# Output projection centred by a column of row sums, and two chunks of the first expert unit in plain fp32

## The edit

`wo` gets a 513th column per chunk, its sum over the 512 outputs, made by ScalarE as it copies `wo` onto itself. The second half of the value product (`FIRST`) is done first and carries that column, so the row mean of the product comes out with it, and ScalarE subtracts it as the rows leave PSUM. `hb` (the residual with the bias) is centred by VectorE ahead of time. So the residual comes out as `x2` at once, `h2` as a buffer is gone, and `h2` is remade later as `x2` plus its mean. The variance comes from a square with a sum on ScalarE in place of the batch statistics on VectorE.

In unit 0, chunks 2 and 3 are not split: TensorE multiplies the loaded weights by a plain fp32 copy of `x2` transposed (`x2T_f`), once per chunk and half. Unit 0 is loaded in two transfers; the load of unit 4 into its buffer also waits for those products. The products of zeros (`keep_busy`) around the transposes are gone. `split_lo` of the third chunk of unit 1 and later ones move within VectorE's list.

```diff
-        wo = sb("wo", [P, DC, D])
+        wo = sb("wo", [P, DC, D + 1])
...
+        LATER, FIRST = 0, 1
+        wide_cols = [slice(0, HW), slice(HW, D + 1)]
+        vo_bank = [ps_acc[:, 0:HW], ps_gu[:, 3, 0:HW + 1]]
+        att_bank = [ps_gu[:, 3, 0:HW], ps_x[:, 0:HW + 1]]
+        minus_vo_mean = vo[:, D:D + 1]
+
+
+        SPLIT_0 = DC // 2
+        x2T_f = vo[:, HW:D].rearrange("p (c v) -> p c v", v=P)
...
+                if u == 0:
+
+                    edge = SPLIT_0 * 2 * HALF
+                    sp.dma_start(raw[:, 0, 0:edge], units[0][:, 0:edge]).then_inc(unit0_in, 16)
+                    sp.dma_start(raw[:, 0, edge:UNIT], units[0][:, edge:UNIT]).then_inc(raw_in[0], 16)
+                    continue
...
-            pool.wait_ge(moments2, 2)
-            pool.tensor_scalar(u3, mv2[:, 1:2], LN_EPS, 1.0, ALU.add, ALU.mult).then_inc(moments2, 1)
-            pool.wait_ge(moments2, 3)
+            pool.wait_ge(squared, 1)
+            pool.tensor_scalar(u3, squares, 1.0 / D, LN_EPS, ALU.mult, ALU.add).then_inc(squared, 1)
+            pool.wait_ge(squared, 2)
             pool.tensor_tensor(k2, u3, exponent[:, 0:1], ALU.pow).then_inc(k2_ready, 1)
...
+            act.activation(gate_part(slot_hi, 0)[:, 0:SPLIT_0, 0, HALF:], gate_w[:, 0:SPLIT_0],
+                           ACT.Copy).then_inc(gate_split, 1)
+
+            def sum_wo(c):
+                act.wait_ge(wo_in, 16)
+                act.activation(wo[:, c, 0:D], wo[:, c, 0:D], ACT.Copy, accum_out=wo[:, c, D:D + 1]).then_inc(wo_summed, 1)
+
+            sum_wo(0)
             qkv_scaled(1)
-            act.activation(gate_part(slot_hi, 0)[:, :, 0, HALF:], gate_w, ACT.Copy).then_inc(gate_split, 1)
+            for c in range(1, DC):
+                sum_wo(c)
...
-            def vo_half(n):
-                act.wait_ge(vo_done, n + 1)
-                act.activation(vo[:, half_cols[n]], vo_bank[n], ACT.Copy,
-                               accum_out=vo_sum[:, n:n + 1]).then_inc(vo_ready, 1)
+            def vo_half(n, count):
+                act.wait_ge(vo_done, count)
+                act.wait_ge(vo_meaned, 1)
+                act.activation(vo[:, half_cols[n]], vo_bank[n][:, 0:HW], ACT.Identity,
+                               bias=minus_vo_mean).then_inc(vo_ready, 1)
 
             split_hi(0, 0)
             split_hi(0, 1)
-            split_hi(0, 2)
             act.wait_ge(softmax_step, 1)
             act.activation(prob[:], scores, ACT.Exp, bias=nmax).then_inc(exp_ready, 1)
-            split_hi(0, 3)
-            vo_half(0)
-            vo_half(1)
+            act.wait_ge(vo_done, 1)
+            act.activation(minus_vo_mean, vo_bank[FIRST][:, HW:HW + 1], ACT.Copy, scale=-1.0 / D).then_inc(vo_meaned, 1)
+            vo_half(FIRST, 1)
             split_hi(1, 0)
             split_hi(1, 1)
-            turned_hi_half(x2T_hi, 0, x2_turned, x2T_hi_ready)
-            turned_hi_half(x2T_hi, 1, x2_turned, x2T_hi_ready)
+            act.wait_ge(x2_turned, 1)
+            act.activation(x2T_f, ps_t[:, FIRST, 0:HW].rearrange("p (c v) -> p c v", v=P), ACT.Copy).then_inc(x2T_f_ready, 1)
+            vo_half(LATER, 2)
             split_hi(1, 2)
+            act.wait_ge(x2T_f_ready, 1)
+            act.activation(x2T_hi[:, SPLIT_0:, :], x2T_f, ACT.Copy).then_inc(x2T_hi_ready, 1)
+            act.wait_ge(x2_ready, 2)
+            act.activation(qkv[:, 2], x2[:], ACT.Square, accum_out=squares).then_inc(squared, 1)
+            turned_hi_half(x2T_hi, LATER, x2_turned, 2, x2T_hi_ready)
             split_hi(1, 3)
             split_hi(2, 0)
             split_hi(2, 1)
...
+                    act.activation(h2_hi, x2[:], ACT.Identity, bias=h2_mean).then_inc(h2_hi_ready, 1)
...
+            dve.tensor_scalar(hb[:], hb[:], hb_mean, None, ALU.subtract).then_inc(hb_centred, 1)
...
-            split_lo(0, 2)
             dve.wait_ge(weighed, 1)
             dve.reciprocal(rinv, weight_sum).then_inc(softmax_step, 1)
             dve.wait_ge(softmax_step, 2)
-            dve.tensor_scalar(rinv_d, rinv, 1.0 / D, None, ALU.mult).then_inc(softmax_step, 1)
-            split_lo(0, 3)
-
-            def attended_half(n):
-                dve.wait_ge(attended, n + 1)
-                dve.scalar_tensor_tensor(out=h2[:, half_cols[n]], in0=ps_h[n], scalar=rinv,
-                                         in1=hb[:, half_cols[n]], op0=ALU.mult, op1=ALU.add).then_inc(h2_ready, 1)
-
-            def centred_half(n):
-                dve.wait_ge(h2_ready, n + 1)
-                dve.tensor_scalar(x2[:, half_cols[n]], h2[:, half_cols[n]], h2_mean, None,
-                                  ALU.subtract).then_inc(x2_ready, 1)
-
+            dve.tensor_scalar(minus_rinv, rinv, -1.0, None, ALU.mult).then_inc(softmax_step, 1)
+
+            def attended_half(n, count):
+                dve.wait_ge(attended, count)
+                dve.scalar_tensor_tensor(out=x2[:, half_cols[n]], in0=att_bank[n][:, 0:HW], scalar=rinv,
+                                         in1=hb[:, half_cols[n]], op0=ALU.mult, op1=ALU.add).then_inc(x2_ready, 1)
+
+            dve.wait_ge(hb_centred, 1)
+            attended_half(FIRST, 1)
             dve.wait_ge(softmax_step, 3)
-            attended_half(0)
-            dve.wait_ge(attn_summed, 1)
-            dve.wait_ge(hb_meaned, 1)
-            dve.scalar_tensor_tensor(out=h2_mean, in0=attn_sum, scalar=rinv_d, in1=hb_mean, op0=ALU.mult,
+            dve.scalar_tensor_tensor(out=h2_mean, in0=attn_sum, scalar=minus_rinv, in1=hb_mean, op0=ALU.mult,
                                      op1=ALU.add).then_inc(h2_meaned, 1)
-            dve.wait_ge(h2_meaned, 1)
-            centred_half(0)
-            attended_half(1)
-            centred_half(1)
-            dve.bn_stats(bn2, h2[:]).then_inc(moments2, 1)
-            dve.wait_ge(moments2, 1)
-            dve.bn_aggr(mv2, bn2).then_inc(moments2, 1)
-            turned_lo_half(x2T_lo, x2T_hi, 0, x2T_hi_ready, x2T_lo_ready)
-            turned_lo_half(x2T_lo, x2T_hi, 1, x2T_hi_ready, x2T_lo_ready)
             split_lo(1, 0)
             split_lo(1, 1)
+            attended_half(LATER, 2)
+            split_lo(1, 2)
+            turned_lo_half(x2T_lo, x2T_hi, LATER, x2T_hi_ready, 2, x2T_lo_ready)
+            dve.tensor_tensor(x2T_lo[:, SPLIT_0:, :], x2T_f, x2T_hi[:, SPLIT_0:, :].bitcast(F32),
+                              ALU.subtract).then_inc(x2T_lo_ready, 1)
+            split_lo(1, 3)
...
             def value_out(n, c):
-                return pe.matmul(vo_bank[n], qkvT[:, 0, c], wo[:, c, half_cols[n]], start=(c == 0), stop=(c == DC - 1))
-
-            value_out(0, 0)
+                if n == FIRST:
+                    pe.wait_ge(wo_summed, c + 1)
+                return pe.matmul(vo_bank[n], qkvT[:, 0, c], wo[:, c, wide_cols[n]], start=(c == 0), stop=(c == DC - 1))
+
+            value_out(FIRST, 0)
             for n in range(2):
                 pe.wait_ge(qkv_ready, 3 + n)
                 if n == 1:
                     pe.wait_ge(hb_ready, 2)
                 turn(k_bank[n], qkv[:, 2, half_cols[n]], k_turned, 2)
-            value_out(0, 1)
+            value_out(FIRST, 1)
             pe.wait_ge(q_ready, 1)
             for c in range(DC):
                 pe.wait_ge(k_ready, c // 2 + 1)
                 ins = pe.matmul(scores, qkvT[:, 1, c], qkvT[:, 2, c], start=False, stop=(c == DC - 1))
             ins.then_inc(scored, 1)
-            value_out(0, 2)
-            value_out(0, 3).then_inc(vo_done, 1)
+            value_out(FIRST, 2)
+            value_out(FIRST, 3).then_inc(vo_done, 1)
             pe.wait_ge(exp_ready, 1)
             pe.transpose(ps_t[:, 0, 0:P], prob[:], ident[:]).then_inc(prob_turned, 1)
-            value_out(1, 0)
-            value_out(1, 1)
+            value_out(LATER, 0)
+            value_out(LATER, 1)
             pe.wait_ge(probT_ready, 1)
             pe.matmul(weight_sum, probT[:], ones[:], start=True, stop=True).then_inc(weighed, 1)
-            value_out(1, 2)
-            value_out(1, 3).then_inc(vo_done, 1)
-            pe.wait_ge(vo_ready, 1)
-            pe.matmul(attn_sum, probT[:], vo_sum[:, 0:1], start=True, stop=False)
-            pe.matmul(ps_h[0], probT[:], vo[:, half_cols[0]], start=True, stop=True).then_inc(attended, 1)
-            pe.wait_ge(vo_ready, 2)
-            pe.matmul(attn_sum, probT[:], vo_sum[:, 1:2], start=False, stop=True).then_inc(attn_summed, 1)
-            pe.matmul(ps_h[1], probT[:], vo[:, half_cols[1]], start=True, stop=True).then_inc(attended, 1)
-            keep_busy(1, ps_gu[:, 3])
-            keep_busy(1, ps_gu[:, 3], HW)
-
-            def turn_x2(n):
-                pe.wait_ge(x2_ready, n + 1)
+
+            def attend(n, count):
+                pe.wait_ge(vo_ready, count)
+                pe.matmul(att_bank[n], probT[:], vo[:, wide_cols[n]], start=True, stop=True).then_inc(attended, 1)
+
+            def turn_x2(n, count):
+                pe.wait_ge(x2_ready, count)
```

(147 more changed lines are left out.)

## What the kernel has to compute

```python
h = rms_norm(rms_norm(emb[ids]) * norm_weight @ proj.T)
q, k, v = split(layernorm(h) @ w_qkv.T + b_qkv)
h = h + softmax(q @ k.T / sqrt(512)) @ v @ w_out.T + b_out
x = layernorm(h)
routing = softmax(x @ gate_w.T + gate_b) + expert_bias     # 8 experts, top 2 kept
for e in range(8):
    g, u = split(x @ w_gate_up[e].T)                       # 704 columns each
    h = h + comb[:, e] * ((silu(g) * u) @ w_down[e].T)
```

## The kernel as it stood

| | us |
|---|---|
| time, median of 3 (lowest to highest) | 146.78 (146.61 to 147.0) |
| the profiled execution | 146.54 |
| its span | 144.9 |
| TensorE busy in it | 136.6 (94%) |
| VectorE busy | 121.6 (84%) |
| ScalarE busy | 102.3 (71%) |
| GpSimd busy | 3.4 (2%) |

### Profiler output for the unedited kernel

The page is one execution under the profiler, slowest core; times in us unless marked ns, Lnnn a source line. Parts: engine busy times, 40 slices in busy tenths (PEclk is TensorE's granted clock), DMA queues, the critical chain, the costliest instruction groups (busy, mean ns, idle before and its releaser), DMA issues.

```text
span 144.9 us, 2530 instructions
## 1 busy us (share of the span) xinstructions
PE 136.6 (94%) x913; PEld 127.6 (88%) x913; DVE 121.6 (84%) x187; ACT 102.3 (71%) x177; POOL 3.4 (2%) x14
## 2 busy tenths in 40 slices
PE   7999999999997999999999999999999999999760
PEld 2977786779997999999999999999999999999650
DVE  2969995889979999999999999999999999722260
ACT  3249728669999987789998889886976788222340
POOL 2000400020000000000000000000000000000000
PEclk9999999999999999999999999999999999999999
DMA  3998999995398888899998999999989940277187
GB/s 98 415 430 342 402 418 429 434 413 218 98 375 330 361 289 326 325 326 354 398 351 348 343 303 396 393 347 381 360 289 344 362 189 0 81 235 255 49 289 254
DMA packets 9067, 44.76 MB, mean 309 GB/s; under 512 B 848, under 2 KB 4960, under 8 KB 5472
## 3 DMA queue, kind: packets, MB, share of 16 engines
q1 hardware_dynamic: 8912, 44.58, 81.0%
q10 hardware_dynamic: 144, 0.02, 0.1%
HBM read 40.41 MB, written 4.19 MB: 308 GB/s over the span
## 4 chain that ended last, share of the span: by engine, by line
PE 80%; ACT 10%; issue 3%; DVE 2%; DVEq 0%; ACTq 0%
PE ps_gu L844 35%; PE ps_acc L876 11%; PE ps_x L876 10%; ACT slot_hi L335 4%; PE ps_gu L890 3%; PE ps_t L855 3%; PE ps_gu L747 3%; PE ps_acc L701 2%; PE ps_t L890 2%; ACT interT_hi L357 2%; PE ps_acc L765 1%; PE ps_acc L722 1%; PE ps_x L722 1%; DVE slot_lo L465 1%; PE ps_gu L710 1%
## 5 line engine op out<-in xcount | busy, mean ns | idle before, releaser
L335 ACT ACTIVATE slot_hi<-raw 128x704 fp32r<-128x704 f32 x64 | 46.8, 786 | 2.4 <-DMA raw<-gate_up 2.3
L465 DVE TENSOR_TENSOR slot_lo<-raw,slot_hi 128x1408 fp32r<-128x1408 f32 x26 | 41.0, 1617 | 0.0
L844 PE MATMUL ps_gu<-slot_hi,x1T_hi 128*128 128x352 f32 x120 | 39.8, 331 | 0.9 <-DVE slot_lo L465 0.8
L844 PE MATMUL ps_gu<-slot_lo,x1T_hi 128*128 128x352 f32 x120 | 38.9, 324 | 0.0
L844 PE MATMUL ps_gu<-slot_hi,x1T_lo 128*128 128x352 f32 x120 | 38.8, 323 | 0.0
L456 DVE TENSOR_TENSOR slot_lo<-raw,slot_hi 128x816 fp32r<-128x816 f32 (+3 forms) x32 | 26.0, 884 | 0.0
L337 ACT ACTIVATE slot_hi<-raw 128x816 fp32r<-128x816 f32 (+3 forms) x32 | 23.0, 783 | 3.9 <-PE ps_acc L876 2.4
L844 PEld LDWEIGHTS ps_gu<-slot_hi,x1T_hi 128*128 128x128 f32 x120 | 22.6, 188 | 1.4 <-issue 1.3
L844 PEld LDWEIGHTS ps_gu<-slot_lo,x1T_hi 128*128 128x128 f32 x120 | 22.6, 188 | 0.0
L844 PEld LDWEIGHTS ps_gu<-slot_hi,x1T_lo 128*128 128x128 f32 x120 | 22.6, 188 | 0.0
L876 PE MATMUL ps_acc<-slot_hi,interT_hi 128*128 128x272 f32 x44 | 12.8, 292 | 0.0
(11 more groups left out here) (177 smaller groups left out, 219.8 us busy)
## 6 DMA issues: line engine op xcount, KB each, us to landing
raw<-gate_up SPq DMA_DIRECT2D x16, 1408.0 KB, 8.5
raw<-down_left SPq DMA_DIRECT2D x4, 1496.0 KB, 8.9
raw<-down_right SPq DMA_DIRECT2D x4, 1320.0 KB, 8.2
raw<-wqkvT SPq DMA_DIRECT2D x3, 1024.0 KB, 8.7
out<-raw SPq DMA_DIRECT2D x4, 544.0 KB, 3.5
raw<-projT SPq DMA_DIRECT2D x2, 512.0 KB, 4.3
wo<-woT SPq DMA_DIRECT2D x1, 1024.0 KB, 13.6
out<-raw SPq DMA_DIRECT2D x2, 480.0 KB, 3.1
```

The lines of the kernel that those rows point to most:

```text
L335: act.activation(gate_part(slot_hi, u)[:, k, :, 0:HALF], gate_raw(u, k), ACT.Copy).then_inc(hi_done, 1)
L465: dve.tensor_tensor(slot_lo[:, u % SPLIT, 0:GATE_COLS].rearrange("p (c n) -> p c n", n=HALF + EXPERTS)[:, 2 * k:2 * k + 4, 0:HALF], raw[:, ...
L844: ins = pe.matmul(ps_gu[:, 2 * (u % 2) + g, 0:HALF], x[:, c], w[:, c, g, 0:HALF], start=(c == 0 and n == 0), stop=(c == DC - 1 and n == 2))
```

## On the chip

Change in run time: +0.47%.

The changed kernel takes 147.68 us (median of 22 runs, 147.08 to 148.38); the kernel before, run beside it, 147.03 (22 runs, 146.44 to 148.08). The ratio is 1.0047, 95% interval 1.0033 to 1.0061: slower by 0.5 to 0.9 us. The profiled execution took 147.64 us with a span of 145.9; before it was 146.54 with 144.9.

What follows compares the result with a forecast made beforehand. TensorE runs almost without a gap from 44.26 us, so only moving that moment pays, through unit 1's start and the ScalarE/VectorE chain to unit 3. Unit 1 0.25 us earlier, router perhaps 0.4: about 0.4 gained, 146.4 us, range 145.8 to 147.0.

Steps and rivals of the forecast that it cites:

- The gain that was counted: Whole kernel: unit 1 0.25 us earlier, the router's columns perhaps 0.4 us earlier; in sum about 0.4 us gained.
- The first transpose of x2: TensorE after attention: it should begin near 28.3 us instead of 29.73, with two value products moved behind the first attention product.
- the detour over the mean: Between the first half's residual, ready at 29.15 us, and the transpose: removing the mean step saves 0.58 us.
- The work behind it up to unit 1: TensorE from 28.3 us to unit 1: about 6.0 us of products and transposes, ending at 34.3 before waits.
- 0.3 of waits: TensorE ahead of unit 1: some 0.3 us waiting for ScalarE's copies, which puts unit 1 at 34.6 us.
- the one value product that fills the wait for the transpose: TensorE ahead of the first transpose: one of two value products (0.9 us together) fills the wait, leaving about 6.0 us.
- The plain products: TensorE in unit 0: four plain fp32 products of 352 columns, 0.59 us each, 2.4 us in all.
- The router: After unit 0's products: its columns finish perhaps 0.4 us earlier, and with them the activation-table switch and chain to unit 3.
- The sums over `wo`: ScalarE ahead of the key scaling: four sums, 0.58 us each plus an accumulator read, barely fit its 2.5 us wait.
- The strongest way to the other side: Attention to unit 0: ScalarE holds TensorE up at each handover, 147.4 us; chance of over 0.3% slower 0.18.

## Review

### Why the prediction was wrong

The forecast was 146.4 us, a gain of 0.4 on 146.78, the median of three runs known then; measured were 147.68 against 147.03 in 22 runs each. Two things made the difference that the runs show.

**The main cause of the loss: SyncE's list is one instruction longer, and its end comes 0.39 us later.** The change loads unit 0 in two transfers, which makes 81 recorded instructions in SyncE's list instead of 80. A pause of 0.40 to 0.45 us follows the 79th in all eight traces. Before, that fell behind SyncE's drain, with which it reports to the others that its last store is done; now it falls between the last branch and that report, and the release of all engines comes 0.64 us after the branch instead of 0.25. Of these 0.39 us 0.16 show in the span (0.74 us from the branch to its end instead of 0.58) and 0.22 as time outside it (1.79 against 1.57 us); from the release to the end of the measured time it is 1.9 us in every profiled run. With one redundant wait of SyncE left out and all else as changed, the kernel took 147.35 us beside 147.10 (ratio 1.0012, 0.9992 to 1.0031), no longer distinguishable from before; with one instruction added to the list of the unchanged kernel that took 147.72 (ratio 1.0040, 1.0014 to 1.0066). The forecast had no term for this: it counted engines at work, left the end of the program as it was, and put no price on unit 0's second transfer.

**The gain that was counted did not come: it was earned and spent again on TensorE and ScalarE.**

- The first transpose of x2 was to begin 1.4 us earlier (28.3 instead of 29.73). Counted from the key scaling (ScalarE scales the keys once the last projection is done) it came 1.60 us earlier (6.06 instead of 7.66 in the second trace of before; 7.71 in the first). That step was right: two value products moved behind the attention product, and the detour over the mean is gone.
- The work behind it up to unit 1 was put at 6.0 us and 0.3 of waits. It took 6.70. This is the step that failed, and in its addition rather than its terms. Two value products (0.9), the attention product (0.5), two transposes (0.9), four plain products (2.4), the router's columns (0.2) and twelve split products (2.0) are 6.9 us; the one value product that fills the wait for the transpose takes 0.45 off, not 0.9, which leaves 6.45 and not 6.0. With the 0.3 of waits the forecast's own terms put unit 1 at 28.3 + 6.75 = 35.05 us, 0.2 later than the 34.86 of before, so there was no gain in them. Measured in the same order were 0.43 for the one value product, 0.43, 0.86, 2.61, 0.34 and 1.89, with a gap of 0.13. The plain products took the 0.59 us each that was forecast, but for the first, which stood behind the gap and took 0.83. So 1.56 of the 1.60 us went back before unit 1, which began 0.04 to 0.08 us earlier (12.76 us after the key scaling, before 12.80 and 12.84) where 0.25 was forecast; that it wasn't later is owed to the transpose, 0.2 us earlier than forecast.
- The router was to be 0.4 us earlier and pull the table switch and the chain to unit 3 along. VectorE could read the router's sum 11.99 us after the key scaling, before 12.09: 0.1 earlier, since the columns stand behind the same dear products. The silu of unit 0 came 0.05 to 0.1 us earlier, and unit 3 began 22.24 us after the key scaling against 22.19 and 22.24 in two traces of before: nothing left.
- The sums over `wo` were thought to fit ScalarE's 2.5 us wait ahead of the key scaling barely. They do: the wait is still there with 0.6 us, and from the scaling of the first projection to that of the keys it is 5.50 us (5.54 before).
- The strongest way to the other side was named as ScalarE holding TensorE up at each handover, with 147.4 us. That isn't what happened: between the transpose and unit 1 TensorE's list is nearly full, with one gap of 0.13 us in the chain, at the wait for ScalarE's copy of the transposed x2. ScalarE does bind one step on. With unit 0 split in full again and the centring kept, unit 1 came 0.51 us earlier but unit 3 0.30 us later, and the kernel took 147.83 us. So the plain products buy ScalarE time at TensorE's expense, and the two parts of the change together leave unit 3 where it was.

What stays open: 0.65 us were measured between the medians, and 0.39 of it is the end. From the key scaling to SyncE's last branch it is 122.28 us in the changed kernel and 122.34 and 122.28 in two traces of before, so the other 0.26 us do not lie there. They are not told apart from the scatter of the start; the key scaling began anywhere from 22.0 to 22.9 us in eight traces, and 22.02 and 22.67 in two of one kernel. The load of `wo` in shorter pieces isn't it: alone in the kernel before, it took 147.02 us beside 147.06. Nor is it ruled out that the longer list costs more than these traces show: the lowest times are 147.08 for the changed kernel and 146.49 with its list shortened, 146.44 for the kernel before and 147.17 with its list lengthened. Why a pause follows the 79th instruction is not shown by any run, only that its place is fixed and that moving the list by one instruction moves what it hits.

### What to carry to other kernels

Align two traces at an event ahead of the change before subtracting them, and take a second trace of the unchanged kernel: here the two starts differed by 0.85 us, the unchanged kernel's two by 0.65, and the stages behind repeat to 0.06 us. Where an effect of half a microsecond is sought, look at the last microsecond of each queue too, and at time less span: an added transfer or wait lengthens a list that nobody counts as busy. And price a reordering over the whole stretch to the next binding event: time won at one handover (1.60 us) is worth only what the full lists behind it leave. Add the terms twice: here they were right to 0.1 us in all, and their sum was 0.45 too low.

### What the runs showed of the hardware that was not expected

- SyncE's last branch is followed by its drain after 0.14 us with 80 recorded instructions in its list and after 0.44 to 0.47 us with 81, in four traces each. The Trainium skill (Advanced Engine Details and Errata, Control Flow Timing) gives about 108 ns for a compare-and-branch. The shorter lists agree if that is counted from the end of the branch's record (33 ns) to the drain, with 108 to 112 ns; the longer ones had 402 to 434. The Trainium skill (Runtime: NRT & Kernel Launch, Instruction fetch mechanics) says that an engine fetches its instructions in blocks and that crossing from one to the next is mostly hidden. A pause at a fixed place in the list would fit such a crossing, but no run here shows the fetch itself, and in the longer lists the pause is not hidden.
- TensorE's first products ran at half their later rate: six products of zeros of 512 columns took 2.74 us (0.46 us each; 512 columns at 1.2 GHz are 0.43), and where the rate rose late, the same four products after them took 1.27 us instead of 0.71. TensorE had been multiplying without a pause since 0.91 us in both. The granted clock reads 1.00 for these stretches, which the durations contradict. The Trainium skill (TensorE: Matmul & The Clock Gate, What's actually happening) has it that the array starts at 1.2 GHz and is released by activity, at a moment that varies from run to run; the traces agree with the slow start and with the varying moment, and what released the rate they do not show.
- A plain fp32 product of 352 columns takes 0.59 us in sequence where three split products of the same chunk take 3 x 0.17 = 0.51, so leaving the split out relieves ScalarE and VectorE, not TensorE.
